# Where scores, the output sum and the side work stand in the eight PSUM banks of a two-layer transformer kernel

## The chip, the cores and the metric

The kernel runs on one core of a Trainium2 chip. Its time is the device time of one execution in microseconds (us); three executions of the kernel before took 1526.67, 1527.5 and 1529.84 us, median 1527.5 us. The engines are TensorE (PE in the rows; its weight loads are PEld), VectorE (DVE), ScalarE (ACT), GpSimd (POOL) and SyncE (SP, which issues DMAs).

## The reference

The input x has 8 batches of 512 tokens of 128 numbers. Two layers are computed, each with two branches that are added to x:

```
xn = layernorm(x);  x = x + L0_attn(xn) + L0_ffn(xn)
xn = layernorm(x);  x = x + L1_attn(xn) + L1_ffn(xn)
```

The part that fills the time is L0_attn, a sigmoid attention with 16 channels of 64 numbers:

```
qz_u, qz_v = xn @ U.T * SCALE, xn @ V.T * SCALE        # 16 channels c of 64 numbers
qh   = sigmoid(einsum('bcsr,bctr->bcst', qz_u, qz_v))  # 512x512 scores for each channel
v1   = einsum('bcst,bctr->bcsr', qh, qz_v)
v2   = einsum('bcst,bcsr->bctr', qh, qz_u)             # the same scores, transposed
L0_attn = (v1 @ U + v2 @ V) * SCALE
```

L0_ffn sends chosen tokens through eight experts and adds the rows back (the "scatter"). L1_attn is a linear attention with a running sum over the tokens in a hierarchical layout, L1_ffn a gated feed-forward.

## The kernel before

**Tiling.** Sigmoid is taken as a tanh. Channels go in pairs, 8 pairs a batch. A pair is done in two *halves*: the first sums v1 (o = 0), the second v2 (o = 1), so a batch has 16 halves, h = 0 to 15. A half has four *units* (u = 0 to 3), one for each block of 128 tokens. For a unit, TensorE computes two score tiles of 128x512, one for each channel of the pair (`scores`, 6 matmuls: three fp32r products of high and low parts for each channel, each fills one PSUM bank), ScalarE takes one tanh over both banks (`tanh_unit`, line 1112, 128x1024 numbers into SBUF), and TensorE multiplies the result with the values and adds it up in one more bank, the *o bank* (`weighted`, 2 matmuls in the code, 4 in the trace since fp32 goes in two parts). After the fourth unit VectorE copies the o bank out in two steps (`evac_o`, lines 818 and 820, semaphore `o_evacuated`).

**Order.** TensorE's queue is written out by hand. A half is: the scores of the four units; then the *middle*, a list of side work `MIDDLE[h]`; then the four weighted sums; then in six of the halves a round that adds up layer 1's output (`y_round`). ScalarE does the four tanhs of the half first and then its share of the middle (copies out of PSUM); VectorE does its share of the middle and then `evac_o`. The middle's steps are: `pu`, `pv`, `pj` in even halves (the next pair's projections, and the projection of the pair before, which needs `o_evacuated` of both its halves), `tu`, `tv` in odd halves (transposes), and layer 1's steps of the batch before: `back`, `norm`, `kq`, `v`, the row steps A, B, C, D (0 to 6) in groups, `gate`, `up`, `down`, `den`, `yo`, and the scatter `sc`.

**Passes.** The pass for batch 0 (i = 0) is written apart. It has only halves 2 to 15 (pair 0 was done earlier, beside the router), and its middles hold only projections, transposes and the scatter (`FIRST_MIDDLE`). Then a loop makes seven passes (i = 1 to 7) of 16 halves each. The last batch's layer 1 follows alone. In all there are 14 + 7 x 16 = 126 halves.

**Banks.** `UNIT_BANKS` names the first of the two banks of each unit, `X_BANKS` the banks that the steps of a middle take in their order, `O_BANK` the o bank, `Y_BANK` the one of the y rounds. The tables are made from these by `users_before`: for each use of a bank they name the use before it in TensorE's order, and `wait_bank` puts the wait for that one's reader in front: `tanh_done` where it is a unit of the same half, an emptied count of VectorE or ScalarE where it is a middle step. A unit of an earlier half needs no wait, since `weighted` has already waited for its tanh. A step of the first pass has the bank that it has in the loop, also where the steps before it in the list are absent. Before the change unit 3 has banks 6 and 7 and the o bank is bank 6, so unit 3's scores wait until the o bank of the half before is copied out (line 1441), and `weighted` may write bank 6 only once unit 3's tanh is done: its first unit waits for all four tanhs of the half (line 1460).

## Time and profile before

| | |
|---|---|
| three executions | 1526.67, 1527.5, 1529.84 us |
| the profiled execution | 1527.5 us, its span 1525.7 us |
| TensorE busy | 1465.7 us, 96% of the span |
| VectorE, ScalarE, GpSimd busy | 838.0, 746.3, 44.5 us |
| mean granted TensorE clock | 0.988 of full speed |

Busy shares are averages. Matmuls overlap and their ends are modelled, so a TensorE that shows as busy all the time has no gap between records; it is what a gap, or a longer step from one start to the next, adds that counts. DMA moves 17.91 MB in all, 12 GB/s, and is no limit here.

### The profile page before, as it was taken

The page shows a single profiled execution, that of the slowest core. Times are in us where ns is not written, and L with a number is a line of the kernel's source. Part 1 is how long each engine was busy: PE and PEld are TensorE (multiplying, and loading weights), DVE is VectorE, ACT ScalarE, POOL GpSimd, SP SyncE. Part 2 cuts the span into 40 slices and gives each one's busy share as a digit, 9 for nine tenths or more (in the row PEclk, how much of TensorE's full clock was granted, in tenths as well). Part 3 has the DMA queues.
Part 4 walks back from the last instruction along what each step waited for, and adds up shares of the span by engine and source line. Part 5 has one row for each costly group of instructions (what it writes and reads, how often), then busy time and mean ns, then how long its engine had stood idle before and what let it go on. Part 6 is the DMA issues. An engine that isn't in the chain of part 4 may idle for free.

```text
span 1525.7 us, 25356 instructions
## 1 busy us (share of the span) xinstructions
PE 1465.7 (96%) x8470; PEld 872.7 (57%) x8470; DVE 838.0 (55%) x1521; ACT 746.3 (49%) x1170; POOL 44.5 (3%) x41
## 2 busy tenths in 40 slices
PE   6999699999999999999999999999999999999977
PEld 2676455556556556556565555555556556555644
DVE  8868633355554555555445554555545554555446
ACT  3336545555454545455545545455545544455521
POOL 4000400000000000000000000000000000000000
PEclk9999899999999999999999999999999999999988
DMA  6002100000000000000000000000000000000000
GB/s 201 1 14 71 37 1 1 0 8 1 1 1 10 8 1 1 10 8 1 1 2 16 1 1 1 10 8 1 1 10 8 1 1 1 10 1 1 1 7 8
DMA packets 24096, 17.91 MB, mean 12 GB/s; under 512 B 1632, under 2 KB 22240, under 8 KB 23936
## 3 DMA queue, kind: packets, MB, share of 16 engines
q1 hardware_dynamic: 23600, 14.27, 3.3%
q8 instruction: 85, 1.39, 0.4%
q0 software_dynamic: 336, 1.64, 0.3%
q14 instruction: 75, 0.61, 0.1%
HBM read 11.70 MB, written 4.19 MB: 10 GB/s over the span
## 4 chain that ended last, share of the span: by engine, by line
issue 86%; PE 8%; DVE 4%; ACT 1%; POOL 1%; DMA 1%; SPq 0%; DVEq 0%; POOLq 0%; ACTq 0%
PE psum L1178 7%; DVE arena L869 0%; DMA x_all<-in_x 0%; DVE upper L628 0%; DVE upper L644 0%; DVE upper L778 0%; DVE upper L776 0%; DVE upper L774 0%; DVE arena L875 0%; DVE upper L772 0%; DVE arena L867 0%; ACT upper L1090 0%; DMA expert_rows<-upper 0%; ACT upper L976 0%; DVE upper L785 0%
## 5 line engine op out<-in xcount | busy, mean ns | idle before, releaser
L1112 ACT ACTIVATE arena<-psum 128x1024 f32<-128x1024 f32 x504 | 475.7, 1030 | 606.3 <-PE psum L1178 597.1
L1178 PE MATMUL psum<-arena 128*64 128x512 f32 x2016 | 460.4, 598 | 2.3 <-ACT arena L1112 2.3
L1178 PEld LDWEIGHTS psum<-arena 128*64 128x64 f32 x2016 | 133.6, 136 | 251.1 <-issue 242.0
L1178 PE MATMUL psum<-v_parts,u_parts 64*128 64x512 f32 (+1 forms) x1568 | 204.5, 400 | 9.0 <-DVE o_hl L820 9.0
L818 DVE TENSOR_SCALAR o_hl<-psum,sums 128x512 fp32r<-128x512 f32 x126 | 94.5, 750 | 205.7 <-PE psum L1178 205.5
L1178 PE MATMUL psum<-u_parts,v_parts 64*128 64x512 f32 x1536 | 196.1, 399 | 4.3 <-issue 3.5
L1178 PEld LDWEIGHTS psum<-v_parts,u_parts 64*128 64x128 f32 (+1 forms) x1568 | 145.4, 185 | 91.2 <-issue 51.1
L1178 PEld LDWEIGHTS psum<-u_parts,v_parts 64*128 64x128 f32 x1536 | 139.4, 184 | 84.8 <-issue 54.4
L976 ACT ACTIVATE arena<-psum 128x512 f32<-128x512 f32 (+3 forms) x186 | 102.3, 606 | 65.5 <-PE psum L1178 47.4
L875 DVE TENSOR_TENSOR arena<-psum,arena 128x512 f32<-128x512 f32 x96 | 65.5, 690 | 123.8 <-PE psum L1178 119.7
L820 DVE SCALAR_TENSOR_TENSOR o_hl<-psum,sums,o_hl 128x512 fp32r<-128x512 f32 x126 | 94.6, 751 | 4.5
L1055 ACT ACTIVATE arena<-psum 128x512 f32<-128x512 f32 x128 | 76.5, 617 | 4.8 <-issue 2.7
L1408 PE MATMUL psum<-ident,arena 128*128 128x128 f32 x512 | 75.3, 278 | 2.1 <-ACT arena L1112 2.0
L737 DVE CAST u_parts<-arena 128x512 fp32r<-128x512 f32 x64 | 27.3, 427 | 82.3 <-ACT arena L1055 76.8
L1408 PEld LDWEIGHTS psum<-ident,arena 128*128 128x128 f32 x512 | 60.6, 143 | 18.9 <-ACT arena L1112 10.1
L869 DVE TENSOR_TENSOR_SCAN arena<-ones,arena 128x512 f32<-128x512 f32 x56 | 68.6, 1224 | 1.9
L1178 PE MATMUL psum<-sel_r,uT_hl 128*128 128x512 f32 x189 | 61.1, 431 | 1.2 <-ACT arena L1112 1.0
L1178 PE MATMUL psum<-o_hl,u_w_hl 128*128 128x512 f32 x189 | 54.0, 394 | 1.7 <-DVE o_hl L820 1.7
L1178 PE MATMUL psum<-sel_r,vT_hl 128*128 128x512 f32 x189 | 54.6, 397 | 0.0
L1178 PE MATMUL psum<-o_hl,v_w_hl 128*128 128x512 f32 x189 | 53.1, 389 | 0.0
L1178 PE MATMUL psum<-arena,top_w 128*64 128x512 f32 x96 | 50.4, 606 | 2.4 <-DVE arena L875 2.4
L1178 PE MATMUL psum<-arena,bot_w 128*64 128x512 f32 x96 | 50.4, 606 | 0.0
(214 smaller groups left out, 1604.5 us busy)
## 6 DMA issues: line engine op xcount, KB each, us to landing
x_all<-in_x SPq DMA_DIRECT2D x4, 512.0 KB, 6.1
upper<-in_we SPq DMA_DIRECT2D x8, 256.0 KB, 2.7
expert_rows<-upper SPq DMA_DIRECT2D x16, 128.0 KB, 2.5
xn_s<-expert_rows SPq DMA_DIRECT2D x8, 256.0 KB, 2.8
out<-x_all SPq DMA_DIRECT2D x8, 256.0 KB, 2.7
arena<-in_e POOLq DMA_DIRECT2D x1, 896.0 KB, 5.1
arena<-in_wi POOLq DMA_DIRECT2D x1, 576.0 KB, 5.5
uT_w<-in_uT SPq DMA_DIRECT2D x1, 512.0 KB, 6.3
```

The lines of the kernel that those rows point to most:

```text
L737: link(nc.vector.tensor_copy(hl[:, par, 0], raw[:]))
L818: nc.vector.tensor_scalar(o_hl[:, o, 0], o_bank[:], total, None, ALU.add).then_inc(s_oh, 1)
L820: nc.vector.scalar_tensor_tensor(o_hl[:, o, 1], o_bank[:], total, o_hl[:, o, 0], ALU.add, ALU.subtract)\
L869: link(nc.vector.tensor_tensor_scan(pre[:], ones[:], ab[:], 0.0, ALU.mult, ALU.add))
L875: nc.vector.tensor_tensor(pc[half][:, r % 2], bk[:], pre[:], ALU.mult).then_inc(s_ld, 1)
L976: return nc.scalar.activation(dst, src, ACT.Copy)
L1055: nc.scalar.activation(raw[:], bk[:], ACT.Copy, accum_out=total[:, par:par + 1]).then_inc(s_prep_free, 1)
L1112: nc.scalar.activation(th_of(un), psum[:, at:at + 2], ACT.Tanh, scale=0.5 * FACTOR_SCALE ** 2).then_inc(s_th, 2)
L1178: return nc.tensor.matmul(out, lhsT, rhs, start=start, stop=stop)
L1408: ins = nc.tensor.transpose(bk[:, t * P:(t + 1) * P], (u_raw if k == 3 else v_raw)[:, t * P:(t + 1) * P], ident[:])
```

## The change

The o bank moves from bank 6 to bank 4, which nothing else uses in the passes. Unit 3 no longer has banks of its own: it takes banks 0 and 1, which unit 0 has used in the same half. Unit 2 moves from banks 4 and 5 to 5 and 6. The middle's steps take 7, 2, 3, 5, 6, 0, 1 in place of 0, 1, 2, 3, 4, 5, 7; the scatter of the first pass takes bank 6 in place of 4. Unit 3's wait for `o_evacuated` and the all-at-once wait of `weighted` are dropped. In their place unit 3's scores wait for unit 0's tanh (by the table), `weighted` waits for `o_evacuated` of the half before at its first unit, and each of its four units waits for its own tanh. The order in which layer 1 alone takes banks at the end is changed too, with as many banks as before.

```diff
-UNIT_BANKS = (0, 2, 4, 6)
-X_BANKS = (0, 1, 2, 3, 4, 5, 7)
-O_BANK, Y_BANK, FIRST_SCATTER_BANK = 6, 7, 4
+UNIT_BANKS = (0, 2, 5, 0)
+X_BANKS = (7, 2, 3, 5, 6, 0, 1)
+Y_BANK, FIRST_SCATTER_BANK = 7, 6
@@
-        o_bank = bank[O_BANK]
-        last_banks, last_y_bank = [bank[n] for n in (0, 1, 3, 4, 5, 6, 2)], bank[Y_BANK]
+        o_bank = bank[4]
+        last_banks, last_y_bank = [bank[n] for n in (6, 0, 1, 2, 5, 4, 3)], bank[7]
@@ scores
                 at = UNIT_BANKS[u % TB]
-                if u % TB == 3:
-                    if isinstance(i, int) and un == FIRST_HALF * TB + 3:
-                        pe.wait_ge(s_ys, E)
-                    pe.wait_ge(s_oe, (i * PAIRS + j) * 2 + o)
                 for bk in (at, at + 1):
                     wait_bank(bk, ("unit", un // TB, u % TB), un // TB, i, second)
@@ weighted
                 if blk == 0:
-                    pe.wait_ge(s_th, i * 128 + 2 * (un + TB - 1) + 2)
+                    pe.wait_ge(s_oe, g * 2 + o)
+                pe.wait_ge(s_th, i * 128 + 2 * un + 2)
```

No instruction that computes is added, removed or put elsewhere on any engine; TensorE's waits move. In the loop, half 7 before: TensorE's scores of units 2 and 3 (`psum<-v_parts,u_parts`, six matmuls each) and the first row group of the middle, D2 with A3 (the `kq_high,e_high` rows), then B4 with C3 (`val_high`, line 1386 prepares a tanh wait).

```order
L1178 MATMUL psum<-v_parts,u_parts 128x512 [waits projection_added,prep_bank_free]
L1178 MATMUL psum<-v_parts,u_parts 128x512 x5
L1441 REGISTER_ALU
L1375 ISA [waits o_evacuated]
L1178 MATMUL psum<-v_parts,u_parts 128x512 [waits l1_y_added]
L1178 MATMUL psum<-v_parts,u_parts 128x512 x5
L1386 REGISTER_ALU
L1178 MATMUL psum<-kq_high,e_high 128x512 [waits tanh_done]
L1178 MATMUL psum<-kq_high,e_high 128x512
L1178 MATMUL psum<-kq_low,e_high 128x512 x2
```

The same place of the changed kernel.

```order
L1178 MATMUL psum<-v_parts,u_parts 128x512 [waits prep_bank_free]
L1178 MATMUL psum<-v_parts,u_parts 128x512 x5
L1386 REGISTER_ALU
L1178 MATMUL psum<-v_parts,u_parts 128x512 [waits tanh_done]
L1178 MATMUL psum<-v_parts,u_parts 128x512 x5
L1375 ISA
L1386 REGISTER_ALU [waits l1_y_added]
L1178 MATMUL psum<-kq_high,e_high 128x512 [waits tanh_done]
L1178 MATMUL psum<-kq_high,e_high 128x512
L1178 MATMUL psum<-kq_low,e_high 128x512 x2
```

Unit 3's wait is now for a tanh, of unit 0. The row group waits for a tanh in both, before for unit 0's (banks 0 and 1), now for unit 1's (A3 stands in bank 2); B4 with C3 waited for unit 1's, and now waits for unit 2's (C3 stands in bank 5).

In the first pass, half 3 before: TensorE's scores, the transposes `tu` and `tv` (line 1408), the scatter (`kq_high` rows with `sel_r`) and the weighted sum (`psum<-arena`).

```order
L1178 MATMUL psum<-v_parts,u_parts 128x512 x17
L1178 MATMUL psum<-v_parts,u_parts 128x512 [waits o_evacuated]
L1178 MATMUL psum<-v_parts,u_parts 128x512 x5
L1408 MATMUL psum<-ident,arena 128x128 [waits prep_bank_free,tanh_done]
...
L1178 MATMUL psum<-sel_r,kq_high 128x512 [waits expert_rows_split,tanh_done]
...
L1178 MATMUL psum<-arena 64x512 [waits tanh_done]
L1178 MATMUL psum<-arena 64x512 x7
```

The same half of the changed kernel.

```order
L1178 MATMUL psum<-v_parts,u_parts 128x512 x11
L1178 MATMUL psum<-v_parts,u_parts 128x512 [waits tanh_done]
L1178 MATMUL psum<-v_parts,u_parts 128x512 x5
L1408 MATMUL psum<-ident,arena 128x128 [waits prep_bank_free,tanh_done]
...
L1178 MATMUL psum<-sel_r,kq_high 128x512 [waits expert_rows_split,tanh_done]
...
L1178 MATMUL psum<-arena 64x512 [waits tanh_done,o_evacuated]
L1178 MATMUL psum<-arena 64x512
L1178 MATMUL psum<-arena 64x512 [waits tanh_done]
```

The wait for the o bank's copy has moved from unit 3's scores behind the whole middle, to the first weighted sum.

## Rows read from the trace of the kernel before

**Rows 1.** Windows: stretch, its us, busy us (count) by engine, granted clock, DMA, GB/s.
```profile
500.00:600.00 100.00, 100.00 (x594) 58.67 (x592) 54.73 (x79) 54.00 (x81) 0.00 (x0) 1.00 0.01 4
```

**Rows 2.** Timeline, TensorE, a loop's half 8: start, us, instructions, idle before.
```profile
716.07 3.01 PE L1178 MATMUL psum<-u_parts,v_parts 64*128 64x512 f32 x24
718.92 0.39 PE L1178 MATMUL psum<-kq_high,e_high 64*128 64x512 f32 x2
722.67 3.65 PE L1178 MATMUL psum<-arena 128*64 128x512 f32 x16
```

**Rows 3.** Timeline, ScalarE, the same half: its first tanh, and all four.
```profile
717.24 1.03 ACT L1112 ACTIVATE arena<-psum 128x1024 f32<-128x1024 f32 x1 [3.68 <-PE psum L1178]
...
717.24 3.78 ACT L1112 ACTIVATE arena<-psum 128x1024 f32<-128x1024 f32 x4 [3.68 <-PE psum L1178]
```

**Rows 4.** Timelines, TensorE in halves 0 and 2 of the loop's first pass; VectorE.
```profile
305.74 3.02 PE L1178 MATMUL psum<-u_parts,v_parts 64*128 64x512 f32 x24
308.69 0.97 PE L1178 MATMUL psum<-sel_r,uT_hl 128*128 128x512 f32 x3
...
325.14 3.36 PE L1178 MATMUL psum<-u_parts,v_parts 64*128 64x512 f32 x24
328.43 0.97 PE L1178 MATMUL psum<-sel_r,uT_hl 128*128 128x512 f32 x3
...
326.73 0.75 DVE L820 SCALAR_TENSOR_TENSOR o_hl<-psum,sums,o_hl 128x512 fp32r<-128x512 f32 x1
```

**Rows 5.** Timelines, TensorE and ScalarE, first pass, half 5.
```profile
206.36 3.06 PE L1178 MATMUL psum<-v_parts,u_parts 64*128 64x512 f32 x24
210.37 0.66 PE L1408 MATMUL psum<-ident,arena 128*128 128x128 f32 x4 [0.26 <-ACT arena L1112]
211.28 1.08 PE L1178 MATMUL psum<-arena 128*64 128x512 f32 x4 [0.26 <-ACT arena L1112]
...
207.46 3.77 ACT L1112 ACTIVATE arena<-psum 128x1024 f32<-128x1024 f32 x4 [5.25 <-PE psum L1178]
```

**Rows 6.** Timeline, TensorE, loop: half 7 (707.15) and half 4 (675.85).
```profile
707.15 3.03 PE L1178 MATMUL psum<-v_parts,u_parts 64*128 64x512 f32 x24
710.01 0.40 PE L1178 MATMUL psum<-kq_high,e_high 64*128 64x512 f32 x2
710.69 0.39 PE L1178 MATMUL psum<-kq_high,e_high 64*128 64x512 f32 x1
...
675.85 3.02 PE L1178 MATMUL psum<-u_parts,v_parts 64*128 64x512 f32 x24
679.61 0.39 PE L1178 MATMUL psum<-val_high,e_high 64*128 64x512 f32 x1
```

**Rows 7.** Timelines, VectorE's last step of half 4, and TensorE's half 5 behind it.
```profile
686.11 0.68 DVE L808 SCALAR_TENSOR_TENSOR arena<-psum,arena 128x512 f32<-128x512 f32 x1
...
686.71 3.05 PE L1178 MATMUL psum<-v_parts,u_parts 64*128 64x512 f32 x24
```

**Rows 8.** Timelines, first pass, half 3 (175.24): TensorE, then two VectorE steps.
```profile
175.24 2.33 PE L1178 MATMUL psum<-v_parts,u_parts 64*128 64x512 f32 x18
186.61 1.65 PE L1178 MATMUL psum<-v_parts,u_parts 64*128 64x512 f32 x6 [9.04 <-DVE o_hl L820]
192.24 3.65 PE L1178 MATMUL psum<-arena 128*64 128x512 f32 x16
...
182.31 0.68 DVE L909 TENSOR_TENSOR kq_low<-arena,kq_high 128x512 fp32r<-128x512 f32 x1
185.81 0.75 DVE L820 SCALAR_TENSOR_TENSOR o_hl<-psum,sums,o_hl 128x512 fp32r<-128x512 f32 x1
```

**Rows 9.** Windows in that half and in halves 4 and 5; granted clock third from the end.
```profile
186.00:188.00 2.00, 1.39 (x6) 0.83 (x6) 0.56 (x1) 0.00 (x0) 0.00 (x0) 0.50 0.00 0
...
200.00:210.00 10.00, 9.97 (x56) 5.63 (x55) 4.25 (x7) 4.60 (x8) 0.00 (x0) 1.00 0.00 0
```

**Rows 10.** Timeline, TensorE, first pass, half 6 (begins at 214.87): its `pj`.
```profile
219.66 0.86 PE L1178 MATMUL psum<-o_hl,u_w_hl 128*128 128x512 f32 x3
```

## The prediction, made before the changed kernel ran

> **What bounds the kernel now.** I read the windows first: between 500 and 600 us TensorE is busy for the whole 100 us and every other engine for some 55 at most, at clock 1.00 [rows 1]. The chain of waits names no engine in the loop, which says the same: TensorE goes from one instruction to the next. So the time is the sum of TensorE's steps, every us that it waits is added, and nothing saved on another engine counts. The reader is to look, in the timeline of one half, for how close behind its own data each block of TensorE begins, since the change only moves waits.
>
> One half of the loop, counted from its first score matmul [rows 2, 3]: 24 score matmuls run in 12 pairs and the middle begins at 718.92 - 716.07 = 2.85. A pair at full pace takes 0.227 (three passes of a row group, 710.01 to 710.69 [rows 6]), so unit 3's three pairs begin at 2.85 - 0.68 = 2.17; in a half of the kind of 686.71 the middle begins at 2.89 and unit 3 at 2.21 [rows 7]. ScalarE's first tanh begins at 717.24 - 716.07 = 1.17 and ends at 2.20; four take 3.78, so one follows another by (3.78 - 1.03)/3 = 0.92, and they end at **2.20, 3.12, 4.03 and 4.95**. In the first pass the first begins at 207.46 - 206.36 = 1.10, all are 0.07 to 0.08 earlier [rows 5]. These ends are the releases that the change makes TensorE wait for.
>
> **What a late release costs.** Half 2 of the loop's first pass shows it on the very instruction in question: unit 3's scores wait for the o bank's copy, which ends at 326.73 + 0.75 = 327.48, 2.34 into the half. The block behind the scores begins at 328.43 - 325.14 = 3.29, in an undisturbed half at 308.69 - 305.74 = 2.95 [rows 4]: 0.34 late, though the release itself came only 2.34 - 2.17 = 0.17 after the normal start. So a late release R costs R + 0.17 less the normal start m. Of the 0.17, 0.05 lies between the end of a tanh and TensorE's start (211.23 to 211.28 [rows 5]); the other 0.12 is a weight load that could not be done ahead and the slower first pair. The bounds are 0.05 (nothing but the release) and 0.17; I take 0.17, the row on the same instruction.
>
> **Unit 3's scores (banks 0 and 1 again).** Release 2.20, normal start 2.17 to 2.21: 2.20 + 0.17 - 2.19 = 0.18 for each half. They were free before: the o bank's copy ended earlier in all halves of the loop but half 2. There the old stall goes (-0.34) and the new one comes: -0.16. No work covers the 0.18: the next thing in TensorE's queue is behind it, and ScalarE, which is paced by its own four tanhs, doesn't reach unit 3's before 4.03, so it neither loses nor gains.
>
> The Trainium skill's page Perfetto Trace Analysis (Optimizing Tensor Performance, Matmuls) wants independent matmul groups to rotate through different PSUM banks, so that one's evacuation overlaps the next group's matmuls. That rule speaks against giving unit 3 the banks of unit 0; the trace agrees, since with three bank pairs the fourth group comes at 2.17 and the first evacuation ends at 2.20.
>
> **The middle.** The steps' banks decide which tanh they wait for. The first step now has bank 7, free in time (the y round's add is done by then); the second bank 2 (unit 1's tanh), the fourth and fifth 5 and 6 (unit 2's), the sixth and seventh 0 and 1 (unit 3's). Delays in one half don't add up: a later release only counts by what it exceeds the lateness there already is.
> - Halves 8 to 13 begin with a group of two steps, and a group waits for both banks: release 3.12 against a start at 2.85 to 2.89, so 3.12 + 0.17 - 2.87 = 0.42 in place of 0.18.
> - Half 7: its second group begins at 710.69 - 707.15 = 3.54 [rows 6] and now has bank 5: 4.03 + 0.17 - 3.54 = 0.66.
> - Half 4: its second group's first matmul begins at 679.61 - 675.85 = 3.76 [rows 6]: 4.03 + 0.17 - 3.76 = 0.44. Its last steps, after 4.3, are behind their releases.
> - Halves 0, 1, 3, 5, 6, 14, 15 begin with a single step; the later ones come after their releases: 0.18 each.
>
> One pass of the loop: 7 x 0.18 - 0.16 + 6 x 0.42 + 0.66 + 0.44 = **4.7 us; seven passes +33**.
>
> What could come late beside this: the next half's unit 0 needs banks 0 and 1, in half 5 behind `pj`, emptied by VectorE's last step, which ends at 686.79, 0.08 after half 5 began [rows 7]. VectorE's chain in half 4 hangs on ScalarE's copies behind the fourth tanh and stays put, while half 5 begins 0.44 later: no stall, though with little to spare.
>
> **The weighted sums.** Their first unit no longer waits for the fourth tanh, but in the loop they begin after 4.95 anyway (722.67 - 716.07 = 6.60 [rows 2]); no gain. The wait for the o bank's copy is met (2.34 at the latest). Three more waits in each half are met before they come: I take nothing, since scores of units 0 to 3, which have such waits too, run at an even pace; the upper bound is a rival below.
>
> **The first pass.** Half 3 has the one long stall: 9.04 us before unit 3, until VectorE's copy ends at 186.56; then unit 3, `tu`, `tv` and the scatter run, and the weighted sums begin at 192.24 [rows 8]. Now those four run during the stall (the scatter's operands are there at 182.31 + 0.68 = 182.99; its eight matmuls at 0.227 each are over by 185.3) and the weighted sums begin at 186.61: **-5.6**. What I save in half 2 is swallowed there, since VectorE's chain sets that end. The later halves go by the same rule, with a step in the bank that it has in the loop: in half 6 `pu` waits for the third tanh, so `pj` comes at 5.49 in place of 219.66 - 214.87 = 4.79 [rows 10], +0.7; in halves 9, 11, 13 `tv` has bank 0 and waits for the fourth tanh, which the weighted sums had waited for; `tv` takes 0.5 from there, +0.5 each, half 7 +0.4; halves 4, 8, 10, 12 +0.2, half 5 and 14 +0.1; half 15 -0.4. Together +3.3, so the first pass is **-2.3**. Bounds: if the granted clock is at its low level (0.50 behind the stall, 1.2 GHz [rows 9]) when the weighted sums begin, their 3.6 us take up to 3.6 more.
>
> **The end.** Layer 1 alone rotates through seven banks as before: 0.
>
> **Sum.** On the profiled execution (span 1525.7, its own time 1527.5, which is also the median, 1.8 lie around the span): 33.0 - 2.3 = +30.7, so **1558.2 us**.
>
> **Rivals.**
> - *Only the release counts (x = 0.05, the weights are loaded ahead of the wait).* For it: the weights' row 211.28 begins only 0.05 behind the tanh. Against: half 2's 0.34. It takes 0.12 off 126 halves, some 15: **1543**.
> - *Met waits cost something.* 3 x 126 = 378 new ones; at 0.05 each, the gap from a release to a start, 19: **1577**. Against: the even pace of the scores.
> - *The clock falls.* It fell behind the 9 us stall. If short stalls did it once in a pass, for as long as here (186.61 to 192.24, 5.6 us, of which half is lost), seven times 2.8 is 20: **1578**. Against: halves 4 and 5 of the first pass have stalls of 0.26, two in half 5 [rows 5], and clock 1.00 [rows 9].
> - *Faster: freeing the o bank wins.* If unit 0's tanh in fact lets its banks go before 2.0, and the groups' releases are not late either, what stays is -2.3 in the first pass and -0.34 in seven halves 2, -2.4: **1523**. It decides from the point where a half's mean stall is under 4.7/119 = 0.04 us. For it: the tanh's record may end after the banks are free, the next one starts 0.11 before it ends. Against: TensorE's start 0.05 after a tanh's recorded end, twice in half 5, never before one.
> - *Nothing happens*, because the old wait was hidden and so is the new: 1527. Against: there is no idle time on TensorE to hide it.
>
> The Trainium skill's page TensorE: Matmul & The Clock Gate (A second HAM failure mode: psum-queue depth-cycling) tells of a kernel that cycled through banks and idled briefly so often that the clock went to and fro. That is the clock rival; by that rule it would be the likeliest, by the rows of the first pass it is not.
>
> **Chances and range.** Forecast 0.72; release only 0.11; met waits 0.07; clock 0.03; faster 0.04; nothing 0.03. A measurement can tell 0.2%, 3 us, from no change. The forecast's own range is 1549 to 1567 (x from 0.12 to 0.20, the clock in half 3); with parts of the second and third cases the range is 1541 to 1574. Slower 0.93, same 0.03, faster 0.04.
>
> **What the profile after would show.** Right: in the loop unit 3's first pair starts 0.05 behind the end of the first tanh, the middle begins at 3.03 to 3.07 in halves with a single first step and at 3.17 with a group of two; a pass takes 4.7 us longer; half 3 of the first pass has its weighted sums at 186.6. Wrong: a middle that still begins at 2.85, weighted sums that take longer than the 3.65 of before [rows 2], a clock under 1.00 in the loop, or a gap before unit 0 of half 5.

## The result, and the profile after

The changed kernel takes 1568.08 us, the median of 4 runs (1565.0 to 1570.67); the kernel before, on the same chip, 1528.59 us. The ratio of their times is 1.0259, with a 95% interval of 1.0246 to 1.0271: slower by 39.5 us. I had forecast slower, 1558.2 us, within 1541 to 1574; the forecast's own range, without its rivals, was 1549 to 1567, and the median lies 1 us above that. The profiled execution took 1564.83 us, span 1563.0 against 1525.7, so its difference is 37.3 us where my sum says 30.7.

The windows first. Line of the changed kernel for 500 to 600 us, to set beside [rows 1] (stretch, its us, busy us and count of TensorE, weight loads, VectorE, ScalarE, GpSimd, then granted clock, DMA share, GB/s), and the group of the weighted sums from the page:

```profile
500.00:600.00 100.00, 100.00 (x567) 55.21 (x567) 52.83 (x77) 52.21 (x79) 0.00 (x0) 1.00 0.01 4
...
L1178 PE MATMUL psum<-arena 128*64 128x512 f32 x2016 | 460.6, 599 | 0.3 <-DVE o_hl L820 0.3
```

TensorE is again busy for all of the 100 us and the clock is 1.00, but it starts 567 matmuls in them where it started 594. The ends of matmuls are modelled, so short stalls between them are drawn as busy time: the count shows them, the share doesn't. The weighted sums take 599 ns each, 598 before: they are not what grew.

Now one half of the loop, the same half 8 as in [rows 2, 3]. The timeline of the changed kernel: start, us, engine, line, operation and count, in brackets idle time ahead and what ended it. First TensorE, then ScalarE's first tanh, then the weight loads:

```profile
728.63 3.30 PE L1178 MATMUL psum<-u_parts,v_parts 64*128 64x512 f32 x24
731.79 0.50 PE L1178 MATMUL psum<-kq_high,e_high 64*128 64x512 f32 x2
735.66 3.65 PE L1178 MATMUL psum<-arena 128*64 128x512 f32 x16
...
729.79 1.03 ACT L1112 ACTIVATE arena<-psum 128x1024 f32<-128x1024 f32 x1 [3.91 <-PE psum L1178]
...
728.63 1.91 PEld L1178 LDWEIGHTS psum<-u_parts,v_parts 64*128 64x128 f32 x18 [0.81 <-issue]
730.93 0.56 PEld L1178 LDWEIGHTS psum<-u_parts,v_parts 64*128 64x128 f32 x6 [0.40 <-ACT arena L1112]
```

The 24 scores take 3.30 us, 3.01 before. Their weight loads now come in two lots: 18, then nothing for 0.40 us until ScalarE has released the banks, then unit 3's 6. The tanh ends at 730.82 and unit 3's first load starts at 730.93, its first matmul at 730.97, **0.14 behind the release, where I had 0.05**. The middle begins 3.16 after the half's start, the weighted sums at 7.03 (6.60 before).

The other places of the sum, TensorE in the loop's half 4 (686.78) and half 7 (719.06), which answer to [rows 6], and in half 3 of the first pass (175.27), which answers to [rows 8]:

```profile
686.78 3.30 PE L1178 MATMUL psum<-u_parts,v_parts 64*128 64x512 f32 x24
690.74 0.39 PE L1178 MATMUL psum<-kq_low,e_high 64*128 64x512 f32 x1
690.86 0.50 PE L1178 MATMUL psum<-kq_high,e_high 64*128 64x512 f32 x1
690.97 0.39 PE L1178 MATMUL psum<-val_high,e_high 64*128 64x512 f32 x1
...
719.06 3.31 PE L1178 MATMUL psum<-v_parts,u_parts 64*128 64x512 f32 x24
723.13 0.50 PE L1178 MATMUL psum<-kq_high,e_high 64*128 64x512 f32 x1
...
175.27 3.21 PE L1178 MATMUL psum<-v_parts,u_parts 64*128 64x512 f32 x24
183.06 0.47 PE L1178 MATMUL psum<-sel_r,kq_high 128*128 128x512 f32 x1 [3.15 <-DVE kq_low L909]
186.55 3.90 PE L1178 MATMUL psum<-arena 128*64 128x512 f32 x16 [0.25 <-DVE o_hl L820]
190.37 3.21 PE L1178 MATMUL psum<-u_parts,v_parts 64*128 64x512 f32 x24
```

The second groups begin at 4.08 and 4.07 after their half's start, which is the third tanh's end (4.03) and 0.05. In half 7 that is 4.07 - 3.54 = 0.53 later than before, with a slower first pair behind it. In half 4 the row that was at 3.76 before, `val_high`, is at 4.19 now, 0.43 later. In the first pass the scatter runs while VectorE is still busy, and the weighted sums begin at 186.55, as forecast.

And one thing that no step of mine had. Half 0 of the loop's third pass, weight loads of the changed kernel, then of the kernel before:

```profile
646.40 1.89 PEld L1178 LDWEIGHTS psum<-u_parts,v_parts 64*128 64x128 f32 x17 [0.90 <-issue]
649.43 0.75 PEld L1178 LDWEIGHTS psum<-u_parts,v_parts 64*128 64x128 f32 x7 [1.14 <-issue]
```

```profile
637.18 2.60 PEld L1178 LDWEIGHTS psum<-u_parts,v_parts 64*128 64x128 f32 x24 [1.33 <-issue]
```

In the kernel before 24 loads run on end. In the changed one there is a break of 1.14 us behind the 17th, in the middle of unit 2, and the page's word for its cause is "issue": no engine is waited for. It is there in passes 2 to 7, 0.85 to 1.14 us long, and not in pass 1.

From the timelines of both kernels I took every half's length, from its first score to the next half's first score. After minus before, in us:

| stretch | forecast | measured |
|---|---|---|
| loop, halves 1, 3, 5, 6, 14 (single first step) | +0.18 each | +0.26, +0.29, +0.24, +0.25, +0.25 |
| loop, half 15 (single, and the way round the loop) | +0.18 | -0.12 |
| loop, half 0 in pass 1; in passes 2 to 7 | +0.18; +0.18 | +0.29; +1.08 |
| loop, half 2 | -0.16 | -0.04 |
| loop, half 4; half 7 | +0.44; +0.66 | +0.45; +0.65 |
| loop, halves 8 to 13 | +0.42 each | +0.43, +0.40, +0.42, +0.39, +0.40, +0.42 |
| the loop, from its first score to its last half's first score (six halves 15) | +32.9 | +39.7 |
| first pass: half 3; the rest | -5.6; +3.3 | -5.5; +3.6 |

With +0.3 ahead of the first pass and -0.7 in the last half and the end this is the 37.3 of the spans.

### The profile page after: what moved, and what is told of

Read it like the earlier page. It is cut to its first block, busy times and chain, and to the rows that moved or that the text cites. A ratio compares the mean times of both kernels' runs of the same rounds, so it can differ in the third digit from the quotient of the medians.

```text
span 1563.0 us, 25542 instructions
## 1 busy us (share of the span) xinstructions
PE 1507.5 (96%) x8470; PEld 868.2 (56%) x8470; DVE 838.2 (54%) x1521; ACT 753.3 (48%) x1170; POOL 44.1 (3%) x41
## 3 DMA queue, kind: packets, MB, share of 16 engines
q8 instruction: 85, 1.39, 0.4%
HBM read 11.70 MB, written 4.19 MB: 10 GB/s over the span
## 4 chain that ended last, share of the span: by engine, by line
issue 86%; PE 8%; DVE 4%; ACT 1%; POOL 1%; DMA 0%; DVEq 0%; SPq 0%; POOLq 0%; ACTq 0%
PE psum L1178 7%; DVE upper L644 0%; DVE upper L628 0%; DVE arena L869 0%; DVE upper L778 0%; DVE upper L776 0%; DVE upper L774 0%; DMA x_all<-in_x 0%; DVE upper L772 0%; ACT upper L1090 0%; DVE arena L875 0%; DVE upper L785 0%; DVE arena L787 0%; DVE arena L867 0%; DVE mv L648 0%
## 5 line engine op out<-in xcount | busy, mean ns | idle before, releaser
L1178 PE MATMUL psum<-v_parts,u_parts 64*128 64x512 f32 (+1 forms) x1568 | 219.7, 407 | 0.0
L1178 PE MATMUL psum<-u_parts,v_parts 64*128 64x512 f32 x1536 | 212.2, 406 | 5.4 <-issue 4.6
L1178 PE MATMUL psum<-kq_high,e_high 64*128 64x512 f32 x152 | 51.7, 487 | 0.0
```

The costliest lines, as they stand in the source:

```text
L1178: return nc.tensor.matmul(out, lhsT, rhs, start=start, stop=stop)
```

## The experiments

Two questions were open: why unit 3 starts 0.14 and not 0.05 behind its release, and what the break in half 0 is. A third had to be asked in earnest too: is it really the waits that cost the time, and not the bank order as such. Each kernel was timed beside the kernel before on its chip.

### One wait in place of two

Unit 3 fills two banks and asks for each; one tanh releases both, so the same wait stands there twice.

```
-                for bk in (at, at + 1):
+                for bk in ((at,) if u % TB == 3 else (at, at + 1)):
```

> The changed kernel with one edit: unit 3's scores wait for the first tanh once, not once for each of its two banks (both banks are released by the same tanh). In the trace of the changed kernel unit 3 starts 0.14 us after the first tanh's end, behind an event wait on the matmul queue, where I had forecast 0.05. Theory A (the second, identical wait costs a sequencer event of about 0.09 us in every half in which the first tanh ends last): unit 3 starts 0.05 us after the tanh's end, each single-step half of the loop is 0.09 shorter, about 8 x 7 x 0.09 = 5 us less in all: 1563 us (1561 to 1565), ratio to the kernel before 1.0225. Theory B (the 0.14 is what a bank handed from ScalarE to TensorE costs, however it is waited for): no change, 1568 us (1566 to 1570).

Measured: 1560.44 us (1555.67 to 1562.29), ratio 1.0208 (1.0181 to 1.0235). In half 8 of the same pass, weight loads and tanh:

```profile
728.28 0.53 PEld L1178 LDWEIGHTS psum<-u_parts,v_parts 64*128 64x128 f32 x6 [0.33 <-ACT arena L1112]
...
727.20 1.03 ACT L1112 ACTIVATE arena<-psum 128x1024 f32<-128x1024 f32 x1 [3.91 <-PE psum L1178]
```

The tanh ends at 728.23 and the load starts 0.05 later. A pass has 16 TensorE records fewer in this trace, one a half: the second copy was an instruction of its own. Halves 1, 3, 5 and 14 lose 0.06 to 0.11 each against the changed kernel, which is theory A; half 6 loses only 0.03. The halves with groups stay at +0.39 to +0.45, half 7 at +0.65: there the group's own wait is the later one. It came out 2.6 below the expected 1563, since the break in half 0 is gone as well (half 0 at 9.74 us in passes 2 to 7, 10.60 in the changed kernel), which theory A alone doesn't explain; the runs with moved code below do. With one wait the loop is 32.8 us longer than before, where my sum for the same stretch says 32.9.

### The wait alone, on the old banks, in two places

The kernel before, with no bank moved, and the wait for the first tanh added at unit 3: once behind the wait for the o bank's copy, once ahead of it.

```
                 if u % TB == 3:
+                    (here, in the second of the two)
                     pe.wait_ge(s_oe, (i * PAIRS + j) * 2 + o)
                 for bk in (at, at + 1):
                     wait_bank(bk, ("unit", un // TB, u % TB), un // TB, i, second)
+                if u % TB == 3:
+                    pe.wait_ge(s_th, i * 128 + 2 * (un - 3) + 2)
```

> The kernel before, banks untouched, with one added wait: unit 3's scores also wait for the first tanh of their half, as in the changed kernel, placed behind the wait for the evacuation that stands there. Theory A (the wait for the tanh alone, not the banks, makes the kernel longer; an event of its own on the queue costs about 0.09 on top of 0.05 and 0.12): the loop gets 7 single-step halves of +0.18 to +0.27, six halves of +0.42 and half 7 +0.66 less only what the order of first group and tanh does, +4.0 to +4.9 us per pass, so 1528.5 + 7 x 4.4 = 1559 us (1554 to 1564). The first pass loses its 5.5 us stall by nothing here, since the output bank is still the one of before, and has 8 halves of +0.2 to +0.4 instead: 2 to 3 us more, 1562 us in all (1556 to 1567). Rival B (the time comes from the banks, the middle's order or the group's waits): within 3 us of 1528.5.

> The same wait as in the run with the tanh's wait behind the evacuation's, but placed ahead of it, so that the wait for the tanh is the one that may become an event of its own on the queue, and the evacuation's stays with the weight load. Theory A1 (a late event on the queue costs 0.09 more than a wait that the weight load itself carries): 8 x 7 x 0.09 = 5 us apart from the other placing, this one the slower if the event carries the tanh, 1562 to 1568 us. Theory A2 (where the wait sits makes no difference): both within 2 us of each other. Rival B as for the other: within 3 us of 1528.5.

Measured: 1553.31 us (1550.56 to 1554.55), ratio 1.0159 (1.0139 to 1.0179), with the wait last; 1563.74 us (1559.98 to 1565.47), ratio 1.0228 (1.0205 to 1.0252), with the wait first. Unit 3's weight loads and the first tanh in half 8, the wait last and then the wait first:

```profile
728.74 0.53 PEld L1178 LDWEIGHTS psum<-u_parts,v_parts 64*128 64x128 f32 x6 [0.33 <-ACT arena L1112]
...
727.66 1.03 ACT L1112 ACTIVATE arena<-psum 128x1024 f32<-128x1024 f32 x1 [3.90 <-PE psum L1178]
```

```profile
730.22 0.54 PEld L1178 LDWEIGHTS psum<-u_parts,v_parts 64*128 64x128 f32 x6 [0.40 <-issue]
...
729.07 1.03 ACT L1112 ACTIVATE arena<-psum 128x1024 f32<-128x1024 f32 x1 [3.91 <-PE psum L1178]
```

The first tanhs end at 728.69 and 730.10, so the loads start 0.05 and 0.12 behind them. With the wait last, halves 1, 3, 5 and 14 are 0.16 to 0.20 longer than before: that is my 0.18, on the old banks. With the wait first they are 0.24 to 0.36 longer, and the release is no longer named, since the load itself didn't wait for it: an event instruction ahead of it on the queue did. So the order in which two waits are written for one instruction decides which is carried by the instruction and which becomes an event of its own, and as an event the late one lets the load start 0.07 to 0.09 later. Averaged over the passes eight halves are 0.05 to 0.10 longer for it, and halves 5, 7, 9, 10, 12 and 14 by 0.16 to 0.20; why these lose twice as much was not tried. With the wait last, the halves with groups grew by 0.2 only, half of what the change did to them, and that was the next question. In both, half 0 in passes 2 to 7 grew by 0.63 and 0.55, again more than the rest: in most of these passes the weight loads stop once more behind the 19th, with "issue" as the cause, until 2.6 to 2.9 us after the half's start.

The time of the first of these was below my sum, 1553 and not 1559, mainly because I had priced six halves at 0.42 as if the group's wait had been added too.

### All waits of the change, on the old banks

To the kernel with the wait last, the waits of the groups:

```
+                    position = 0
                     for work in MIDDLE[h] if second else FIRST_MIDDLE[h]:
                         kind = work[0]
+                        position += len(steps_of(work))
...
+                                released_by = (0, 1, 1, 2, 2, 3, 3)[position - 1]
                                 for step in work[1]:
-                                    wait_x_bank(step, h, i, second)
+                                    wait_x_bank(step, h, i, None if released_by else second)
+                                if released_by:
+                                    pe.wait_ge(s_th, i * 128 + 2 * (h * TB + released_by) + 2)
                                 row_spread(work[1], L, [x_bank(step) for step in work[1]])
```

(`position` counts the middle's steps; `None` leaves the unit's wait in `wait_bank` out, by three lines changed there that are not shown, and the stronger one stands below it. The three waits that the change adds to the weighted sums are not in this run.)

> The kernel before, banks untouched, with all of the changed kernel's waits for tanhs in the loop: unit 3 waits for the first tanh (as in the run with the tanh's wait behind the evacuation's), and each group of row products waits for the tanh that releases its bank in the changed kernel (the second unit's for the first group, the third's where a second group's last step stands in the fourth or fifth place). With the wait at unit 3 alone the halves with groups grew by 0.21 us each, in the changed kernel by 0.42. Theory A (waits are all there is to it): halves 4 and 8 to 13 grow to +0.40 to +0.45 over the kernel before, half 7 to +0.65, the single-step halves stay at +0.17, so 6 x 0.21 + 0.44 = 1.7 us per pass or 12 us in all on top of the 1553.3 of that run: 1565 us (1561 to 1568), unless the gap behind the loop's branch moves again. Theory B (the banks themselves, as a transfer between engines, make up the second half of the cost): the halves with groups stay at +0.21 and the time at 1553 (1551 to 1556).

Measured: 1565.87 us (1563.8 to 1567.41), ratio 1.0245 (1.0229 to 1.0261). Half 8, its scores and the begin of its middle:

```profile
729.26 3.21 PE L1178 MATMUL psum<-u_parts,v_parts 64*128 64x512 f32 x24
732.41 0.50 PE L1178 MATMUL psum<-kq_high,e_high 64*128 64x512 f32 x2
```

The middle begins at 3.15, as in the changed kernel. Half 4 +0.44, half 7 +0.65, halves 8 to 13 +0.39 to +0.43, single-step halves +0.16 to +0.24: with every bank where it was, the changed kernel's loop is there, but for the second copy of unit 3's wait and what happens around the branch. In halves 4 and 7 to 13 the two agree within 0.02 us, so there the waits are all of it, and the bank order as such costs nothing.

### Shorter tanhs

Each tanh over half of its columns, in both kernels, so that banks come free earlier. The kernels leave out half of the tanh's work, and the weighted sums read old values there.

```
-  nc.scalar.activation(th_of(un), psum[:, at:at + 2], ACT.Tanh, ...)
+  nc.scalar.activation(th_of(un)[:, :, 0:T // 2], psum[:, at:at + 2, 0:T // 2], ACT.Tanh, ...)
```

> The changed kernel with each tanh of a unit taken over half of its columns, so that a tanh takes some 0.5 us less and its banks come free that much earlier (half of the tanh's work is left out; the weighted sums read old values there). Release theory: the first tanh then ends near 1.7 us after the half's start, before unit 3's turn at 2.17, and the first group's bank is free before the group: the changed kernel's loop comes back to within 1 us per pass of the kernel before's with the same short tanhs, and what is left is the gap of about 0.9 us behind the loop's branch in passes 2 to 7, less the 1.9 us that the first pass gains: this one 0 to +6 us against the other short one, where it was +39.5 with full tanhs. Rival (the bank order, which bank follows which, costs the time on TensorE or in the evacuations): +30 or more remains.

> The kernel before with the same short tanhs (half of the tanh's work is left out), the partner of the changed one with short tanhs. TensorE's own work sets most halves here, so it should fall little: the release of unit 0's bank ahead of the middle (2.88 against a tanh's end at 2.20) is already early. Expected 1520 to 1528 us; the pair's difference is what counts: 0 to 6 us by the release theory, 30 or more by its rival.

Measured: 1521.07 us (1516.14 to 1521.86) changed, 1520.66 us (1516.66 to 1523.04) before. Half 8 with short tanhs in the changed kernel: its scores, its middle, its first tanh; in the last fence the scores of the kernel before:

```profile
707.80 3.01 PE L1178 MATMUL psum<-u_parts,v_parts 64*128 64x512 f32 x24
710.65 0.39 PE L1178 MATMUL psum<-kq_high,e_high 64*128 64x512 f32 x2
...
708.97 0.60 ACT L1112 ACTIVATE arena<-psum 128x512 f32<-128x512 f32 x1 [3.91 <-PE psum L1178]
```

```profile
708.85 3.01 PE L1178 MATMUL psum<-u_parts,v_parts 64*128 64x512 f32 x24
711.70 0.39 PE L1178 MATMUL psum<-kq_high,e_high 64*128 64x512 f32 x2
```

The first tanh ends 1.77 after the half's start, 0.40 ahead of unit 3's turn, and both kernels have the same half: scores 3.01, middle at 2.85. A change that cost 39 us costs 0.4 when the releases come 0.43 earlier. In the loop little is left of it: half 2, now 0.3 shorter, half 0, 1.27 longer in passes 2 to 7, and half 15, 0.1 shorter; the other halves agree within 0.02. The 0.4 is a balance, not a zero: half 0 alone is 7.6 us, and without the break in it the change would have gained some 7 us here, by my estimate from these two numbers.

The Trainium skill's page Perfetto Trace Analysis (Optimizing Tensor Performance, Matmuls) asks for independent matmul groups to go round through different banks. These runs agree and say when it matters: with three pairs of banks in turn unit 3 loses nothing at a release of 1.77 and 0.25 a half at 2.20, the turn being at 2.17.

### The break in half 0: the same code, moved

Small matmuls, long ahead of the passes and in no one's way, shift all later TensorE instructions in the program. 16 of them:

```
+            for _ in range(16):
+                mm(bank[7][:, 0:8], uT_w[:, 0:P], xn1T[:, 0, 0:8])
             mm(bank[7][:], uT_w[:, 0:P], xn1T[:, 0], True, False)
```

> The changed kernel with 16 matmuls of 8 columns more on TensorE, long ahead of the passes (about 16 x 0.06 = 1 us at most, likely hidden), which shifts every later TensorE instruction by 32 places in the program's memory. In the changed kernel's passes 2 to 7 the last pair of unit 2's matmuls in half 0 comes 1.1 us after the pair before it, with no wait in the records; the kernel before has no such gap there. Theory A (the instructions behind the loop's branch come late, and the place where TensorE runs out of them hangs on where the code lies): the gap moves to another pair or shrinks in these passes, and the time falls by up to 6 x 0.7 = 4 us: 1564 to 1569. Rival B (a wait or a piece of data that the records do not show): the gap stands at the same pair with the same 1.1 us, 1568 us (1567 to 1570).

Measured: 1568.33 us (1565.6 to 1572.48). The break is gone: half 0 takes 9.77 us in passes 2 to 7, as in pass 1 (9.81), and 10.60 in the changed kernel. The time as a whole did not fall, though: the passes began 6.0 us later (172.97 in place of 166.93), not 1, and half 3 of the first pass was 1.9 us longer. Why half 3 was longer was not tried. One number of that text was wrong: the page of the profile counts 32 matmuls more, not 16, so a matmul of plain float32 is two of them with a weight load each here, and the shift is 64 instructions.

What travels meanwhile can be seen. The page's DMA queues of the changed kernel, one line, and the same queue in the window 646.90 to 648.20, behind the start of half 0 at 646.43 (packets, MB, share of 16 engines):

```profile
q8 instruction: 85, 1.39, 0.4%
...
q8 instruction: 1, 0.02, 4.9%
```

1.39 MB in 85 packets is 16 KB each, and 4.9% of 16 engines for 1.3 us is 1.0 us for this one. Each pass from the second on has one of them that starts 0.4 to 0.5 us after half 0 does. The next two runs ask whether the break is tied to such a block.

> The changed kernel with 4 small matmuls more ahead of the passes (16 in the earlier run): the code of the loop lies 8 instructions later. In the changed kernel TensorE's stream breaks off after the 17th weight load behind the loop's branch, 3.0 us after half 0 begins, while a transfer of instructions that began 0.5 us after the branch is under way or has just landed. Theory A (the transfer brings a block of instructions that begins at a fixed address, and TensorE stands at its border until it is usable, 3.0 us after the branch): the break comes 4 weight loads earlier, behind the 13th, and ends at the same 3.0 us, so that the gap between two weight loads is about 1.3 + 0.45 = 1.75 us and half 0 is 11.0 us in passes 2 to 7 (10.60 in the changed kernel); 6 x 0.4 = 2.4 us more, 1571 us (1568 to 1574) with some 1 us for the matmuls themselves. Rival B (the gap hangs on something else than the code's place, and 16 matmuls removed it by the shift in time): the gap stays behind the 17th weight load, or is gone as with 16.

> The same with 8 small matmuls, 16 instructions. Theory A (a border at a fixed address, usable 3.0 us after the branch): the break comes behind the 9th weight load, with a gap of about 2.2 us, and half 0 takes 11.5 us in passes 2 to 7; by the same rule 16 matmuls would have put the border about at the branch itself, where no break was seen, so somewhere between 8 and 16 the block would have to become part of what is fetched first. Rival B: gap behind the 17th weight load or none, half 0 at 10.6 or 9.8 us.

Measured: 1575.61 us (1574.64 to 1576.57) with 4, 1592.25 us (1590.92 to 1593.58) with 8. Weight loads of half 0 in pass 3, with 4 and then with 8:

```profile
648.31 1.02 PEld L1178 LDWEIGHTS psum<-u_parts,v_parts 64*128 64x128 f32 x10 [1.36 <-issue]
651.19 1.55 PEld L1178 LDWEIGHTS psum<-u_parts,v_parts 64*128 64x128 f32 x10 [1.85 <-issue]
```

```profile
651.91 0.29 PEld L1178 LDWEIGHTS psum<-u_parts,v_parts 64*128 64x128 f32 x3 [1.32 <-issue]
654.61 1.36 PEld L1178 LDWEIGHTS psum<-u_parts,v_parts 64*128 64x128 f32 x8 [2.40 <-issue]
```

(Some loads have no record in the last line.) The break moved from behind the 17th load to the 10th and the 3rd, earlier by 7 each time, and grew from 1.14 to 1.85 and 2.40 us in this pass; its end stays 2.6 to 3.1 us behind the start of the half in all passes. I had said 13th and 9th: the shift was 16 and 32 instructions, by the same miscount. In the compiled program all three breaks stand at one place: the loop's first instruction is TensorE's number 2488, 2504 and 2520, and the last load ahead of the break is number 2527 in all three. The traces bear the shifts out: TensorE's records ahead of the loop's first score, waits and register steps included, are 3105, 3121 and 3137. With 16 matmuls the loop begins at 2552, behind that place. The other kernels fit too: in the three with waits added on the old banks number 2528 is the 19th load, where they stop, and with unit 3's wait written once it is the 24th, due at about 2.6, and no break is seen. So theory A holds in its core: TensorE comes to a fixed border in the program, behind number 2528, before what lies behind it can be used. That this is the block of 16 KB in the queue above is not shown, and two things speak against so simple a tie: in these kernels the transfer has ended 1.8 us after half 0 began at the latest, 1 us or more before the break does, and the kernel with 16 matmuls has one at the same time and no break.

The costs grew more than the breaks did: half 0 by 1.43 and 3.02 us on average, where 0.71 and 1.26 were added to the break. The windows of the kernel with 4 right behind the break of pass 3, then of the kernel with 8, right behind the break and a little later:

```profile
651.20:653.00 1.80, 1.80 (x10) 1.50 (x12) 1.12 (x2) 1.02 (x1) 0.00 (x0) 0.58 0.01 5
...
654.70:658.00 3.30, 3.30 (x16) 2.67 (x18) 2.23 (x5) 1.75 (x2) 0.00 (x0) 0.50 0.01 2
661.00:664.00 3.00, 3.00 (x15) 1.75 (x15) 1.78 (x4) 1.27 (x4) 0.00 (x0) 1.00 0.01 3
```

The granted clock fell to its lower level, 0.50 (1.2 GHz), behind breaks of 2.40 us and of 1.85 us (0.58 is the mean of a window that holds some full speed). It did not do so each time: with 4 matmuls in three of the six passes, at breaks of 1.84 to 2.15, and with 8 in five of six, at 2.35 to 2.67. The two kinds of pass show its price: with 4 matmuls half 0 is 3.2 us longer than before where the clock fell, and 1.7 to 2.0 where it stayed. In the changed kernel, behind breaks of 0.85 to 1.14 us, it stayed at 1.00 in all six:

```profile
649.50:652.00 2.50, 2.50 (x13) 1.89 (x14) 1.45 (x3) 1.90 (x4) 0.00 (x0) 1.00 0.01 3
```

Last, the same test on the kernel before, which has no such break: number 2528 is there the first load behind the 24 of the scores, due at 2.95 in any case. The edit is the one above, with 4.

> The kernel before, unchanged but for 4 small matmuls more ahead of the passes, which are 16 instructions in the compiled program (each matmul of plain float32 is two weight loads and two matmuls). In the changed kernel and its versions with 4 and 8 such matmuls the break behind the loop's branch stood behind TensorE's instruction number 2528 of the compiled program each time, at the 17th, 10th and 3rd weight load of the pass, and ended 2.7 to 3.1 us after half 0 began. In the kernel before number 2528 is behind the 24th weight load, which TensorE reaches at 2.95 us anyway. Theory A (a block border at a fixed place in the program, usable 3.0 us after the branch, and it has nothing to do with banks or waits): here number 2528 is behind the 18th weight load, due at 2.17; TensorE breaks off there until 3.0 in passes 2 to 7, half 0 takes 9.52 + 0.8 = 10.3 us, six times 0.8 is 4.8, and the small matmuls cost 0.5 to 1: 1534 us (1531 to 1537), ratio 1.0035. Rival B (the break belongs to the changed kernel's banks or waits): half 0 stays at 9.52 and the time within 1.5 us of 1528.5.

Measured: 1533.78 us (1532.73 to 1537.74), ratio 1.0046 (1.0028 to 1.0063). Weight loads of half 0, pass 3:

```profile
637.23 1.92 PEld L1178 LDWEIGHTS psum<-u_parts,v_parts 64*128 64x128 f32 x18 [1.68 <-issue]
640.29 0.55 PEld L1178 LDWEIGHTS psum<-u_parts,v_parts 64*128 64x128 f32 x6 [1.14 <-issue]
```

The break is behind the 18th load, which is number 2528 here. Half 0 takes 10.48 us in passes 2 to 7, 9.52 before. The other halves of these passes are within 0.03 us of the kernel before on average (half 15 varies by some 0.4 from pass to pass in either). Of the 6.2 us between the medians 5.8 lie in half 0, so they come from where the code lies and from neither banks nor waits.

The Trainium skill's page Runtime: NRT & Kernel Launch (Instruction fetch mechanics) says that instructions come in blocks of 16 KiB, 256 of them, ahead of use, and that a taken branch to a place that isn't held breaks this and stalls the engine. The trace agrees on the size (85 packets of 16 KB), and on a stall after the branch. By that section's words the stall would come ahead of the target's first instruction; here 3 to 19 weight loads and nearly all of their matmuls ran first, and the stall stood at the border behind them.

### A version that keeps the gain

The change gained something in two places: half 3 of the first pass, where it took the long stall out, and half 2 of the loop, where unit 3 no longer met the late copy of the o bank. Both can be had on the old banks. In half 3 of the first pass alone, unit 3 and the two transposes take other banks; and in the loop's half 1 VectorE copies the o bank ahead of the rows.

```
+FIRST_OWN = {("unit", FIRST_HALF + 1, 3): 0, ("tu", 1): 7, ("tv", 1): 2}
...
-                    if second and h == L1_AT["back", 0]:
+                    late = second and h == L1_AT["back", 0]
+                    if late:
                         l1_statistics(i - 1)
-                        l1_rows(i - 1)
                     evac_o(g, j, o, some_before)
+                    if late:
+                        l1_rows(i - 1)
```

(What is not shown: the two tables and the waits of half 3 read `FIRST_OWN`, and the wait for the o bank's copy stands at that half's first weighted sum.)

> A version meant to keep what the change gained and drop what it cost. It is the kernel before with two edits. First, in half 3 of the first pass alone unit 3 uses banks 0 and 1 and the two transposes banks 7 and 2, and the wait for the evacuation moves from unit 3 to the first weighted sum, as in the change; all other halves keep the banks of before. The change shortened this half from 20.58 to 15.10 us. Second, in half 1 of the loop VectorE evacuates the output bank before it makes the rows, not behind them: in half 2 the kernel before starts unit 3 0.20 to 0.34 us late, behind that evacuation (2.34 after the half's start against 1.66 elsewhere). Expected: -5.0 to -5.5 us from the first, -7 x 0.2 = -1.4 to -2.4 from the second, 1521 us (1519.5 to 1523), ratio 0.995. Rival for the first: VectorE, late in that half, only moves the stall into half 4 (then -0 to -1). Rival for the second: the rows are then late for the half after, and the loop gains nothing or loses 1 to 2 us.

Measured: 1521.19 us, the median of 5 (1518.85 to 1522.63), against 1528.57; ratio 0.9955 (0.9941 to 0.9968). This beats both kernels, the one before by half a per cent. TensorE in half 3 of the first pass (173.77) and in the loop's first half 2 (318.09), and VectorE's copy in the latter:

```profile
173.77 3.22 PE L1191 MATMUL psum<-v_parts,u_parts 64*128 64x512 f32 x24
185.20 3.65 PE L1191 MATMUL psum<-arena 128*64 128x512 f32 x16
188.78 3.04 PE L1191 MATMUL psum<-u_parts,v_parts 64*128 64x512 f32 x24
...
318.09 3.01 PE L1191 MATMUL psum<-u_parts,v_parts 64*128 64x512 f32 x24
321.03 0.97 PE L1191 MATMUL psum<-sel_r,uT_hl 128*128 128x512 f32 x3
...
318.99 0.75 DVE L831 SCALAR_TENSOR_TENSOR o_hl<-psum,sums,o_hl 128x512 fp32r<-128x512 f32 x1
```

Half 3 takes 15.01 us (20.58 before), and half 4 behind it 10.53 as before (10.54): VectorE gave nothing back. In half 2 the copy ends 1.65 into the half, not 2.34, the middle begins at 2.94, not 3.29, and the half is 0.30 to 0.34 shorter in each pass. 5.6 and 7 times 0.32 are 7.8 us; measured were 7.4 between the medians.

## Why the prediction was right, and where it was not

- **Waits, not banks, and TensorE pays all of them.** Right, and shown twice: the waits without the banks give the changed kernel's loop, and the banks with early releases leave 13 of its 16 halves as they were, to within 0.02 us.
- **R + 0.17 - m.** The rule holds for an instruction that carries its wait itself: 0.16 to 0.20 a half with the wait last on the old banks. **The step that failed is its use on unit 3.** I read the 0.05 and the 0.12 in places where a release is asked for once, and counted unit 3's new wait as one; it stands there twice, for two banks of the same tanh, and the second copy is an event of its own. The term should have been 2.20 + 0.26 - 2.19 = 0.27, not 0.18. In halves 0, 1, 3, 5, 6, 14 and 2, where that wait is the last, measured less forecast is 0.62 us a pass (half 0 by its pass 1), 4.3 in seven. The run with one wait takes 0.53 of the 0.62 away. What it leaves is mostly half 6, +0.23 with one wait too, and stays open. It could have been seen ahead: the diff takes the wait out of a branch and leaves it to a loop over two banks.
- **Groups, halves 4 and 7.** Forecast 0.42, 0.44, 0.66; measured 0.39 to 0.43, 0.45, 0.65. There the doubled wait at unit 3 is covered by the later release of the group. In half 4 the number does not tell that the third tanh was the cause: its first group, two steps as in halves 8 to 13, is late by 0.42 on the same rule, and `val_high` at 690.97 follows the row ahead of it, at 690.74, at the usual 0.23. Both readings give the same there, which is luck.
- **Half 15.** -0.12 in place of +0.18, 0.30 less a pass or 1.8 us in the six passes that can be measured. TensorE's idle time at the branch is shorter: 0.90 us for the weight loads in place of 1.33 (the rows of half 0 above). Ahead of unit 0 fewer wait instructions stand in the changed kernel, but they can't be all of it: with the same instructions there, half 15 is +0.11 in the kernel with one wait and +0.12, +0.08 and +0.10 in those with 4, 8 and 16 small matmuls. The place of the code seems to count here too; the cause stays open.
- **Half 0.** Missed altogether: +1.08 in place of +0.18 in six passes, of which 0.79 is the difference to pass 1, the break: 4.7 us in six passes. I asked of each edit what it makes TensorE wait for, and never where it moves the code; the edit adds waits, some of them events of their own, and the loop's first instruction went from TensorE's number 2470 to 2488.
- **The loop's sum.** 32.9 + 4.3 (unit 3) + 4.7 (break) - 1.8 (half 15) - 0.5 (the eight halves with groups) = 39.6, measured 39.7. Half 15 hides a good part of the first error, so that the total alone would have pointed to one missing term, not two. That the time still fell into the stated range is due to the width that the rivals gave it.
- **The weighted sums and met waits.** 599 ns against 598, and halves 4 and 7 to 13 have the same length with the changed kernel's waits at the weighted sums and without them (the run with all tanh waits on the old banks), so met waits cost nothing that shows: that rival is out. So is the one in which only the release counts: 0.12 behind the release is in every single-step half.
- **The first pass.** Half 3 -5.5 (forecast -5.6), the rest +3.6 (forecast +3.3). The bound of 3.6 us for a low clock was not reached. The clock was at 0.50 during the scatter, and the weighted sums took 3.90 us in place of 3.65:

```profile
184.00:186.00 2.00, 2.00 (x6) 1.28 (x4) 1.93 (x4) 0.00 (x0) 0.00 (x0) 0.50 0.46 131
```

- **The clock.** 1.00 in the loop (behind stalls of 0.26 too it had been 1.00 [rows 9]). By the rule of the Trainium skill's page TensorE: Matmul & The Clock Gate (A second HAM failure mode: psum-queue depth-cycling) many short stalls make the clock go to and fro. Here stalls of 0.3 us in every half did not. But the rival was no idle one: with the break at 1.85 us the clock fell in three of six passes, and at some 2.5 us in five of six, at 1.5 us or more a time.
- **Faster.** What that rival asked for, a release before 2.0, is the pair with short tanhs, and there the change costs 0.4 us in place of 39.5, with the break's 7.6 us in it. The rival's mechanism was right, its condition wasn't met.

The middle of 3.16 in half 8 is what I had given for a group of two. The 0.05 behind the tanh in unit 3, and 3.03 to 3.07 for single steps, did not come: it was 0.14, and 3.10 to 3.12 in halves 5 and 6 and 3.23 to 3.25 in halves 0 (pass 1), 1, 3, 14 and 15. With one wait halves 5 and 6 are at 3.05 and 3.06, as forecast, and the others at 3.13 to 3.16; their middle began at 2.95 to 2.99 before, not at the 2.85 to 2.89 from which I had made the mark. So the profile would have told the doubled wait from its first half.

## What to carry to other kernels

Before moving a buffer, write down when its new release comes and when its user is due: here unit 3's release came 0.03 us after its turn, and that wait alone made the kernel 25 us longer, where an early release cost nothing. The late case cost the 0.17 of restarting TensorE at a lateness of 0.03 (the single-step halves of that run) as at 0.17 (half 2 before the change). Ask for each release once, and write the wait that comes last as the last one ahead of the instruction, so that the instruction carries it. And when a gap opens behind a loop's branch that no semaphore explains, shift the code by a few instructions before looking for a cause in the data flow.

## What the hardware showed that I had not expected

- A fixed border in the program, in most passes usable only 2.6 to 3.3 us after half 0 begins: TensorE broke off there for 0.8 to 2.7 us where it came well before (four kernels shown above, and the changed one with short tanhs). With nothing but a few small matmuls added far ahead, this moved the time between 1528 and 1534 us for the kernel before, and between 1568 and 1592 us for the changed one, a falling clock included.
- The same wait written twice costs 0.09 us on TensorE's start if it is the one that ends last, and two waits in one order or the other differ by 10 us over this kernel (1553.3 and 1563.7).
- A break of TensorE can bring the granted clock from 1.00 to 0.50: those of 1.84 to 2.15 us did it in three passes of six, those of 2.35 to 2.67 us in five of six, those of 0.85 to 1.14 us in none.
- A TensorE that the profile calls busy for 100.00 of 100 us may be stalled 0.3 us in every half: a pass takes 171.5 us in place of 165.8 at the same share, and only the count of matmuls started, 567 against 594, says so.
